# Routing of a sparse expert layer: all one-hot products ahead of the last shared-expert rounds, with the slots as the stationary side and the first gathers inside the routing's block

**Profiler page.** One profiled execution on the slowest core, in us unless ns is written; L12 is line 12 of the kernel. 1 busy time (PEld: TensorE's weight loads), 2 busy tenths in 40 slices (PEclk: granted clock), 3 DMA queues, 4 the chain that ended last, 5 costly groups with the idle time before them and its releaser, 6 DMA issues. The chain is left out here.

```text
span 772.1 us, 27097 instructions
## 1 busy us (share of the span) xinstructions
PE 553.0 (72%) x8784; PEld 374.4 (48%) x8785; DVE 488.5 (63%) x1971; ACT 271.6 (35%) x996; POOL 323.9 (42%) x489
## 2 busy tenths in 40 slices
PE   4996999999706971256666666603899799999930
PEld 3764555555304540246666666602766455555510
DVE  5552666666436358278888888888474466666626
ACT  1331333333203440346666666522242233333300
POOL 4165677776400014122222222255026677777520
PEclk9697999999957995555555555555889999999975
DMA  7995222232063111821111001120100222223107
GB/s 267 347 377 186 70 93 88 85 84 72 2 207 122 58 52 55 56 58 27 27 27 27 7 22 25 27 56 0 56 1 0 71 91 83 86 87 82 50 1 272
DMA packets 52554, 65.75 MB, mean 85 GB/s; under 512 B 24374, under 2 KB 45590, under 8 KB 51424
## 3 DMA queue, kind: packets, MB, share of 16 engines
q1 hardware_dynamic: 39216, 37.55, 16.6%
q0 software_dynamic: 9216, 21.00, 9.1%
q10 hardware_dynamic: 4080, 6.69, 2.5%
HBM read 48.42 MB, written 20.97 MB: 90 GB/s over the span
## 5 line engine op out<-in xcount | busy, mean ns | idle before, releaser
L1367 PE MATMUL bank<-work 32*32 32x16 f32 x6112 | 120.6, 227 | 71.0 <-ACT work L1290 46.3
L1367 PEld LDWEIGHTS bank<-work 32*32 32x32 f32 x6112 | 110.4, 152 | 81.2 <-issue 78.1
L775 PE MATMUL bank<-w_gu,work 128*64 x384 | 136.1, 498 | 2.3 <-ACT work L713 1.1
L775 PE MATMUL bank<-work 128*64 128x384 f32 x384 | 136.2, 498 | 0.0
L631 POOL DMA_INDIRECT res_d<-work,put x96 | 97.9, 1020 | 60.3 <-DVE work L660 45.6
L625 POOL DMA_INDIRECT work<-xln_d,take x96 | 98.2, 1023 | 34.2 <-issue 28.0
L801 PE MATMUL bank<-w_d,work 128*64 x384 | 92.7, 381 | 1.9 <-ACT work L727 1.8
L801 PE MATMUL bank<-work 128*64 128x256 f32 x384 | 92.7, 381 | 0.0
L675 DVE COPY work<-w_gu 128x768 f32 x96 | 57.9, 603 | 39.8 <-issue 27.3
L775 PEld LDWEIGHTS bank<-w_gu,work 128*64 128x64 f32 x384 | 48.9, 138 | 64.1 <-issue 63.2
L801 PEld LDWEIGHTS bank<-w_d,work 128*64 128x64 f32 x384 | 51.3, 137 | 42.2 <-issue 23.2
(11 more groups left out here) (216 smaller groups left out, 1082.2 us busy)
## 6 DMA issues: line engine op xcount, KB each, us to landing
w_gu<-w_gu_in SPq DMA_DIRECT2D x3, 3456.0 KB, 24.9
work<-res_d SPq DMA_DIRECT2D x16, 512.0 KB, 6.6
w_d<-w_d_in SPq DMA_DIRECT2D x3, 1152.0 KB, 28.6
xln_d<-work SPq DMA_DIRECT2D x16, 128.0 KB, 1.8
w_gu<-w_gu_in ACTq DMA_DIRECT2D x1, 1920.0 KB, 11.8
w_d<-w_d_in SPq DMA_DIRECT2D x3, 576.0 KB, 30.8
work<-xln_d,take POOLq DMA_INDIRECT x96, 3.1
res_d<-work,put POOLq DMA_INDIRECT x96, 2.4
```

The lines of the kernel that those rows point to most:

```text
L775: mm = pe.matmul(ps_gu[v][q, 0:2 * I], xt[:, v, f * P + q.start:f * P + q.stop], w, start=(f == 0), stop=(f == DH - 1), tile_position=(0, ...
L1367: mm = pe.matmul(out[q, f], lhs[q, f], rhs[q, f], start=start and f == 0, stop=stop and f == 1, skip_group_check=True, tile_position=(b, b))
```

**Timings so far.**

- time, median of 3 runs: 775.27 us (772.13 to 1350.68)
- profiled execution, its own time: 773.86 us
- span of the profile: 772.1 us
- mean granted TensorE clock: 0.772
- PE busy: 553.0 us (72%)
- DVE busy: 488.5 us (63%)
- POOL busy: 323.9 us (42%)
- ACT busy: 271.6 us (35%)

**Computes.**

```python
logits = xf @ router_w.T + router_b                 # 32 experts
top_vals, top_idx = jax.lax.top_k(logits, 4)
rw = jax.nn.softmax(top_vals, axis=-1) * 1.8
g = silu(einsum('th,eih->tei', xf, gate_w))         # i = 192
u = einsum('th,eih->tei', xf, up_w)
routed = einsum('tei,ehi,te->th', g * u, down_w, combine)
shared = silu(xf @ shared_gate_w.T) * (xf @ shared_up_w.T) @ shared_down_w.T
x = x + 0.5 * (routed + shared)
```

**Change tried.** Within `route`, TensorE does the products of all eight groups in a row, ahead of the shared rounds 6 to 9. The tile's one-hot times the pair's number is made by VectorE in one operation for each of the four choices (`is_equal`, then `mult`), and GpSimd's product is gone. The positions' one-hot (128 slots) is now the stationary operand and the tile's one-hot (48 tiles) the moving one, so the sum comes out with slots on partitions: the copy to `turn` and the transpose back are gone. The operations that make `take` come before `put` and wait less for each other. GpSimd runs the shared rounds 0 to 5, then issues the first six gathers inside the routing's block; VectorE takes over GpSimd's share of rounds 6 to 9. In `expert_tiles` the first six gathers and the eight warm-up products on TensorE are gone.

```diff
--- before.py
+++ after.py
@@ -208,7 +208,7 @@
         ("top", (NT, 8)), ("top_i", (NT, 8)), ("expert", (NT, 8)), ("members", (NT, E)),
         ("before", (NT, E)), ("slot_of", (NT, E)), ("slot", (NT * K,)),
         ("slot_tile", (NT * K,)), ("slot_pos", (NT * K,)), ("shared", (1664,)),
-        ("turn", (P,)), ("small", (656,))])
+        ("small", (656,))])
 
 
 def layer_stats(dve, inverse_ready, V, x, loaded, done):
@@ -281,6 +281,7 @@
         "p (u k q) -> p u k q", u=2, k=K)
     B = carve(V["shared"], [("gated", (2, I)), ("h", (2, D)), ("ht", (2, D)), ("y", (D,))])
     gated, h, ht, y = (B[n] for n in ("gated", "h", "ht", "y"))
+    xg = tile_views(S)["xg"]
     bank = S["bank"]
     ps_t, ps_l = bank[0:2], bank[2]
     ps_cum, ps_all, ps_pair = bank[4], bank[5], bank[6]
@@ -295,9 +296,8 @@
     xt_ps, xt_ready, logit_ps = g("xt_ps"), g("xt_ready"), g("logit_ps")
     shifted_ready, exp_ready = g("shifted_ready"), g("exp_ready")
     members_ready, cum_ps = g("members_ready"), g("cum_ps")
-    pos_ready, tile_ready, onehot_ready, pair_ps = g("pos_ready"), g("tile_ready"), g("onehot_ready"), g("pair_ps")
-    col_ready, col_ps, later_ready, row_ps, pair_ready = (
-        g("col_ready"), g("col_ps"), g("later_ready"), g("row_ps"), g("pair_ready"))
+    pos_ready, tile_ready, pair_ps, take_ready = g("pos_ready"), g("tile_ready"), g("pair_ps"), g("take_ready")
+    col_ready, col_ps, later_ready, row_ps = g("col_ready"), g("col_ps"), g("later_ready"), g("row_ps")
     step, zeroed = g("route_step"), g("sh_zeroed")
     sh_gu, sh_gated, sh_h, sh_turned, sh_ht, sh_down, sh_y, sh_added = (
         g("sh_gu"), g("sh_gated"), g("sh_h"), g("sh_turned"), g("sh_ht"), g("sh_down"), g("sh_y"), g("sh_added"))
@@ -397,24 +397,35 @@
                 u = j % 2
                 if j >= 2:
                     dve.wait_ge(pair_ps, j - 1)
-                dve.tensor_tensor(is_tile[:, u], S["count"][:, 0:TILES].unsqueeze(1).broadcast_to([P, K, TILES]),
-                                  at(V["slot_tile"], j).unsqueeze(2).broadcast_to([P, K, TILES]),
-                                  ALU.is_equal).then_inc(tile_ready, 1)
+                for k in range(K):
+                    dve.tensor_scalar(is_tile[:, u, k, :], S["count"][:, 0:TILES], at(V["slot_tile"], j)[:, k:k + 1],
+                                      S["pair_row"][:, j, k:k + 1], ALU.is_equal, ALU.mult).then_inc(tile_ready, 1)
                 dve.tensor_tensor(is_pos[:, u], S["count"][:].unsqueeze(1).broadcast_to([P, K, P]),
                                   at(V["slot_pos"], j).unsqueeze(2).broadcast_to([P, K, P]),
                                   ALU.is_equal).then_inc(pos_ready, 1)
             dve.wait_ge(row_ps, 1)
             dve.tensor_scalar(S["tile_expert"][:], ps_row[0:1, 0:HALVES], float(E - 1), None, ALU.min)
+
             dve.wait_ge(pair_ps, NT)
-            dve.tensor_copy(V["turn"][0:TILES, :], ps_pair[0:TILES, 0:P]).then_inc(pair_ready, 1)
-
-            dve.wait_ge(pair_ps, NT + 1)
-            pair = ps_row[:, P:P + TILES]
-            then(dve.tensor_scalar(row_f, pair, -1.0, None, ALU.add))
-            then(dve.tensor_scalar(empty, pair, 0.0, float(SKIP), ALU.is_equal, ALU.mult))
-            then(dve.tensor_tensor(S["put"][:], row_f, empty, ALU.add))
-            then(dve.tensor_scalar(S["take"][:], row_f, 0.0, None, ALU.max))
-            then(dve.tensor_scalar(S["take"][:], S["take"][:], T - 1, None, ALU.bitwise_and))
+            pair = ps_pair[:, 0:TILES]
+            dve.tensor_scalar(row_f, pair, -1.0, None, ALU.add).then_inc(step, 1)
+            dve.tensor_scalar(empty, pair, 0.0, float(SKIP), ALU.is_equal, ALU.mult).then_inc(step, 1)
+            dve.wait_ge(step, n[0] + 1)
+            dve.tensor_scalar(S["take"][:], row_f, 0.0, None, ALU.max).then_inc(step, 1)
+            dve.wait_ge(step, n[0] + 3)
+            dve.tensor_scalar(S["take"][:], S["take"][:], T - 1, None, ALU.bitwise_and).then_inc(take_ready, 1)
+            dve.tensor_tensor(S["put"][:], row_f, empty, ALU.add)
+
+
+            dve.wait_ge(sh_h, LATE)
+            dve.wait_ge(sh_added, LATE - 2)
+            for j in range(LATE, NT + 2):
+                if j < NT:
+                    dve.wait_ge(sh_gated, 2 * (j + 1))
+                    dve.tensor_tensor(h[:, j % 2, 0:I], h[:, j % 2, 0:I], gated[:, j % 2, :],
+                                      ALU.mult).then_inc(sh_h, 1)
+                dve.wait_ge(sh_y, j - 1)
+                dve.tensor_tensor(x[:, j - 2, :], x[:, j - 2, :], y, ALU.add).then_inc(sh_added, 1)
 
         @block.gpsimd
         def _(pool):
@@ -428,23 +439,21 @@
                     pool.wait_ge(sh_y, j - 1)
                     pool.tensor_tensor(x[:, j - 2, :], x[:, j - 2, :], y, ALU.add).then_inc(sh_added, 1)
 
-            def pairs(j):
-
-                pool.wait_ge(tile_ready, j + 1)
-                pool.tensor_tensor(is_tile[:, j % 2], is_tile[:, j % 2],
-                                   S["pair_row"][:, j, :].unsqueeze(2).broadcast_to([P, K, TILES]),
-                                   ALU.mult).then_inc(onehot_ready, 1)
-
             pool.memset(h[:, :, I:D], 0.0).then_inc(zeroed, 1)
             if tag == "a":
                 pool.wait_ge(zeroed, 1)
                 pool.memset(S["w_d2"][IR:P, :, :], 0.0).then_inc(zeroed, 1)
                 pool.wait_ge(zeroed, 2)
-            for j in range(NT + 2):
+            for j in range(LATE):
                 shared(j)
 
-                for t in {5: (0, 1, 2, 3), 6: (4, 5), 7: (6, 7)}.get(j, ()):
-                    pairs(t)
+
+            pool.wait_ge(xn_out, 16 * NT)
+            pool.wait_ge(take_ready, 1)
+            for u in range(RING):
+                pool.indirect_dma_start(xg[:, u, :], None, S["xln_d"],
+                                        bass.IndirectOffsetOnAxis(ap=S["take"][:, u:u + 1], axis=0)
+                                        ).then_inc(S["sem"](f"xg_in{u}"), 16)
 
         @block.scalar
         def _(act):
@@ -552,27 +561,31 @@
             def pairs(j):
 
                 u = j % 2
+                pe.wait_ge(tile_ready, K * (j + 1))
                 pe.wait_ge(pos_ready, j + 1)
-                pe.wait_ge(onehot_ready, j + 1)
                 for k in range(K):
-                    mm = pe.matmul(ps_pair[0:TILES, 0:P], is_tile[:, u, k, :], is_pos[:, u, k, :],
+                    mm = pe.matmul(ps_pair[:, 0:TILES], is_pos[:, u, k, :], is_tile[:, u, k, :],
                                    start=(j == 0 and k == 0), stop=(j == NT - 1 and k == K - 1))
                 mm.then_inc(pair_ps, 1)
 
-            for j in range(6, NT + 2):
-                pairs(2 * (j - 6))
-                pairs(2 * (j - 6) + 1)
+            for j in range(NT):
+                pairs(j)
+            for j in range(LATE, NT + 2):
                 shared(j)
-            pe.wait_ge(pair_ready, 1)
-            pe.transpose(ps_row[:, P:P + TILES], V["turn"][0:TILES, :],
-                         S["ident"][0:TILES, 0:TILES]).then_inc(pair_ps, 1)
-
-
-def expert_tiles(nc, S, tag):
-
-    W = carve(S["work"][:, NT * D:], [
+
+
+LATE = 6
+
+
+def tile_views(S):
+    return carve(S["work"][:, NT * D:], [
         ("xg", (RING, D)), ("y", (RING, D)), ("xt", (2, D)), ("gated", (2, I)), ("h", (2, D)), ("ht", (2, D)),
         ("up_b", (2, DH * 2 * I)), ("down_b", (2, DH * D))])
+
+
+def expert_tiles(nc, S, tag):
+
+    W = tile_views(S)
     xg, xt, gated, h, ht, y, up_b, down_b = (
         W[n] for n in ("xg", "xt", "gated", "h", "ht", "y", "up_b", "down_b"))
     bank = S["bank"]
@@ -620,8 +633,7 @@
             last_row = pool.to_reg(ROWS - 1)
 
             def gather(s):
-                if s >= RING:
-                    pool.wait_ge(x_ps, s - RING + 1)
+                pool.wait_ge(x_ps, s - RING + 1)
                 pool.indirect_dma_start(xg[:, s % RING, :], None, S["xln_d"],
                                         bass.IndirectOffsetOnAxis(ap=S["take"][:, s:s + 1], axis=0)
                                         ).then_inc(x_in[s % RING], 16)
@@ -633,7 +645,7 @@
                                         oob_is_err=False).then_inc(y_out[s % RING], 16)
 
             for s in range(TILES + LAG):
-                if s < TILES:
+                if RING <= s < TILES:
                     gather(s)
                 if s >= LAG:
                     scatter(s - LAG)
@@ -818,7 +830,6 @@
                     if in_range(n, u, t):
                         turn_h(n, u, t)
 
-            warm_up(pe, S, ps_y[1], 8)
             turn_x(0, 0, 0)
             turn_x(0, 0, 1)
             steps(pe, step, PAIRS + 1, WARM)
```

**Forecast.** It took a serial chain up to the first gather as the bound, with TensorE full behind it (29.90 of 30 us). Gains of 6.4, 4.9 and some 2 us sum to 13.3, from 774 to 761 us; 8 in 10 between 755 and 768.

**After the run.** The kernel now needs 0.93% more time.

| | before | changed |
|---|---|---|
| time, median | 774.85 us (6 runs) | 780.39 us (6 runs) |
| ratio to before, 95% interval | 1 | 1.0093 [1.0059, 1.0126] |
| span of the profile | 772.1 us | 777.6 us |
| routing block ends, pass a / pass b | 63.4 / 600.4 us | 72.3 / 608.2 us |
| first expert product, pass a / pass b | 71.14 / 606.45 us | 74.44 / 609.92 us |

The change made the kernel 0.9% slower. The one execution of 1350.68 us counts in the median before (774.42 us without it) but not in the ratio; by the means of the other runs, 773.36 and 780.52 us, the difference is 7.2 us, by the medians 5.5.

What follows compares the result with a forecast made beforehand.

Steps and rivals of the forecast that it cites:

- The wait for the first gather goes away: Start of both expert stages: first products near 64.7 us against 71.14 and 606.45, gaining 6.4 and 4.9 us.
- VectorE needs 1.1 to 1.3 us a group, the products end near 53.5 us: One-hot products in routing: VectorE's pace per group, from 45.7 us for the third group to an end near 53.5.
- The order costs nothing: Routing: all pairs moved before the last four shared rounds; the forecast's sum held no cost for this.
- The sum: Whole kernel: 6.4 and 4.9 us at the expert starts and some 2 us more, 13.3 us from a typical 774.
- The clock stays up through the products: One-hot products in routing: no fall of the clock was counted there; only the last shared rounds were named for one.
- The strongest way to the slower side: Last shared rounds fall to half clock, both expert stages start at half clock behind a later block end: 779 us; no own chance.
- The block closes when its compute is done, near 62 us: End of the first pass's routing block: shared rounds end near 62 us, block closes about 1 us before its earlier 63.1.
- In pass a the gathered rows lie ready when the block closes near 62 us: First pass: indices near 55 us, six gathers at 1.25 us end near 62.5, beside the four shared rounds.
- Without the gap some 2 us come back in the first expert products: First expert products, 0.64 us apart in pass one, 0.32 in pass two: without the idle gap some 2 us more gained.

**Why the prediction was wrong.**

The forecast was 761 us, 13.3 us under a typical 774; measured were 780.39 us against 774.85 before, 5.5 us more by the medians. The main cause: **the early gathers and the ready rows did gain 9.9 us between the end of the routing's block and the first expert products (5.6 and 4.3 us in the two passes), but the block ended 9.0 and 6.0 us later, because all one-hot products in a row took TensorE longer, at half clock for the last part, and because the block couldn't end before its gathers had landed.** With a wide moving side, which holds the clock, and only two gathers in the block, the kernel took 0.9976 [0.9945, 1.0007] of the time before, against 1.0093 [1.0059, 1.0126] as changed. These two edits together are called both cures below.

By the traces, counted from VectorE's first one-hot of a pass (pass a, pass b):

| us against before | pass a | pass b | read from |
|---|---|---|---|
| new form, new order and VectorE's share, net | +2.6 | +3.2 | end of TensorE's work, both cures against before |
| clock at half in the products and a round | +3.1 | +3.0 | the same, changed against both cures |
| from there to the end of the block | +3.3 | -0.2 | drain of the gathers, in pass a |
| end of the block to the first expert product | -5.6 | -4.3 | rows ready, no wait for the gather |
| first two expert tiles | -0.6 | +1.6 | clock |
| sum | +2.8 | +3.3 | |

Point by point:

- **The wait for the first gather goes away: right.** 7.7 and 6.0 us from the end of the block to the first expert product became 2.1 and 1.7.
- **VectorE needs 1.1 to 1.3 us a group, the products end near 53.5 us: mis-sized.** A group took 1.46 us (0.86 from the first of the four small operations to the positions', and 0.6 for that). At full clock, with the moving side widened, the last product gave way to the first round at 55.8 us, 2.3 us after the forecast.
- **The order costs nothing: wrong.** The sum set the two orders side by side and counted only removed work. Before, TensorE had rounds to do while VectorE made one-hots (13.89 of 13.9 us busy); now it idles for a part of each group, and then the four rounds follow with their hand-overs: 2.6 and 3.2 us, and this is net of a gain. With the new form of the products alone, in the old order, TensorE was through 17.9 us after the first one-hot in both passes; before it was 20.0 and 19.7, with both cures (the new order at full clock) 22.6 and 22.8. So the form gave 2.1 and 1.8 us, and the new order, with VectorE's share of the last rounds, took 4.6 and 4.9.
- **The clock stays up through the products: wrong, and named only for the last rounds.** It fell to 0.50 (1.2 GHz) after four groups in both passes, and came back at the end of the first round's products. It cost 3.1 and 3.0 us. The strongest way to the slower side, put at 779 us, had a fallen clock and a late block; it was close to the measured 780.4, but it placed the fall in the last rounds: of these only the first began at 0.50, carried over from the products, and the rest ran at 0.99. That its figure was close is luck.
- **The block closes when its compute is done, near 62 us: wrong.** This step cost pass a most (3.3 us). The six gathers keep GpSimd's queue draining until they have landed: 72.3 us, 4.1 us after VectorE, and 0.6 us in pass b. That the exit waits for the gathers, and not for the traffic as such, is shown by the kernels without gathers in the block: under the same loads it ended at 63.4 (before) and 60.7 (new form, old order). In pass a the drain also hides what a faster TensorE gives back: with products of the identity as a filler the clock held there and TensorE was through at 64.5, but the block ended at 73.1; with the wide moving side VectorE was through at 67.3 and the block ended at 71.2. How far the two losses hide each other in the time isn't settled. Timed, the wide moving side alone gave 1.0083 and two gathers alone 1.0066, neither clear of the changed kernel's 1.0093 by the intervals, and both together 0.9976. In the traces, counted from the first one-hots, the third tiles' transposes of the two passes began 3.6 us (wide moving side) and 3.1 us (two gathers) sooner in sum than in the changed kernel, and 4.9 us with both.
- **In pass a the gathered rows lie ready when the block closes near 62 us: wrong.** The first gather was issued at 57.6 us (both cures), 59.3 (changed), 60.2 (two early gathers), 61.7 (new form, old order) and 64.4 (before), and in none of the kernels was the first wait for gathers over before 69.0 us, be it the drain or TensorE's. In pass b, without loads of weights, the same wait is over some 3 us after the issue. The loads still take 75% of the DMA engines' time between 64 and 66 us with both cures and 47% as changed, and their last packets move near 69 us. That they delay the gathers rests on this comparison; the kernel wasn't run without the loads. The Trainium skill, "DMA: Bandwidth & Descriptors", section "Queues, rings and completion order", says that each DMA engine goes round its queues packet by packet, and that a transfer's signal lands only behind every earlier write of that engine, whatever the queue. The first agrees with the packets of both queues between 61 and 67 us. The second would fit the drain with both cures, which outlasts the gathers' own packets by 2 us, but no run isolates it; in the changed kernel the gathers' packets move until about 71.4 us, 0.9 us ahead of the drain's end.
- **Without the gap some 2 us come back in the first expert products: wrong.** They ran at half clock in pass a again, and now in pass b too (4.4 us for two tiles instead of 2.7). Where TensorE used to warm up it now idles, 5.35 and 1.85 us at the block's end and 0.76 and 0.95 us for VectorE's copies. That this is the cause is borne out in pass a alone: with the warm-up put back the clock was 1.00 there, in pass b 0.75, and the kernel took 781.78 us, ratio 1.0089 [1.0056, 1.0121]. The third tile's transposes then began 1.5 us earlier in pass a and 0.9 later in pass b, counted from the first one-hot.

What is left open: what exactly makes the clock fall in the products. 48 columns moving, all groups in a row: it fell in all six passes traced. The same between rounds: in neither of two. 128 columns in a row, with gaps of 0.33 us: in none of four. 48 columns with products of the identity in the gaps: in one of two. So it is not the gaps alone. The Trainium skill, "TensorE: Matmul & The Clock Gate", section "The HAM clock gate (the "warmup" mystery)", has the array's clock follow how busy the array has been lately; nothing here contradicts that, but the busy time of the profile does not tell the two cases apart: from 47.5 to 50.4 us TensorE counted as busy for 2.13 of 2.90 us in the changed kernel, where the clock then fell, and for 2.26 us with both cures, where it didn't.

**What to carry to other kernels.**

An early transfer is only early if nothing waits for it by the way: where a block's exit waits for a queue's outstanding gathers, issuing them inside the block moves the wait from one engine to all. When independent work is taken out from between narrow products, price the idle time and the clock as well as the removed instructions. Before making a transfer earlier, too, look at what else the DMA engines carry then: beside the loads of weights, gathers issued anywhere between 57.6 and 64.4 us ended the wait for them no sooner than 69.0.

**What the runs showed of the hardware.**

- GpSimd's queue drains at a block's end until its indirect gathers have landed: in pass b the drain was over 3.2 us after the start of the last issue with six gathers and 2.9 with two, where a gather itself took 2.7 to 3.0 us from issue to landing; with none the drain took 0.82 us.
- Beside the loads of weights (DMA share 0.95) GpSimd's queue kept draining for 10 us behind the start of the second of two indirect gathers of 128 rows (59.0 to 69.0), against 3 us in pass b without the loads.
- TensorE's granted clock fell to 0.50 in a run of float32 products of 128x128 by 48 columns, after waits of 0.81, 0.40 and 0.40 us between the groups, stayed there for seven microseconds in which the engine is shown as busy (6.91 of 7.00), and rose about 2.7 us into the products of 384 columns behind them.
- Starting a stage sooner need not end its first tiles sooner: in pass b expert products begun 1.7 us earlier at a clock of 0.62 came to the third tile at the same point (30.3 us after the first one-hot) as those begun later at 1.00.
